# LSTM and Fourier feed-forward layer on 8 cores: recurrence ahead of the spectrum's folding, G and M made amid step 2

## What was changed

The queue loads w and u ahead of the spectrum and the basis, x of steps 1 and 2 between the pieces of w, and each half of a weight signals its own arrival. On TensorE the second x is turned after the first part and not within it, and G and M move from ahead of step 1 into the x parts behind step 2's h parts: G after gate C, M after gate F. The spectrum is folded in place in its landing buffers in steps 1 and 2 on VectorE, and G_lo, the unfolding of M and x2 of step 0 come behind h of step 2. x2 of steps 0 to 3 and the feed-forward of steps 0 to 2 run one or two steps later (in steps 3 to 5). The first x is rounded by VectorE, not ScalarE. x of steps 5 to 7 has buffers of its own, in the place of the basis, and is loaded when M is done. x2 of step 0 is turned by DMA, and the bank of some of step 0's gates is another.

The core of the diff:

```diff
             def load_x(t):
-                if t >= X_RING:
-                    sp.wait_ge(out_ready["pool"], t - X_RING + 1)
+                if t > X_FIRST:
+                    sp.wait_ge(m_done, KC)
                 sp.dma_start(x_at[t], x[t]).then_inc(x_loaded[t], 16)
...
             load_x(0)
-            load(("w", C))
+            load_piece(("w", C), 0)
+            load_piece(("w", C), 1)
             load_x(1)
+            load_piece(("w", C), 2)
+            load_piece(("w", C), 3)
             load(("w", I))
+            load_x(2)
             load(("w", O))
+            load(("w", F))
+            load(("u", C))
+            load(("u", I))
+            write_blocks("x", 2)
+            load(("u", F))
+            load(("u", O))
+            read_blocks("x", 2)
+            load_x(3)
             load_spectrum(0)
-            sp.dma_start(edge[0:1], spectrum_edge).then_inc(edge_loaded, 16)
-            load(("w", F))
             load_spectrum(1)
+            write_blocks("h", 1)
+            read_blocks("h", 1)
             sp.dma_start(t_hi_raw[:], basis_hi).then_inc(basis_hi_loaded, 16)
             sp.dma_start(t_lo_raw[:], basis_lo).then_inc(basis_lo_loaded, 16)
-            load(("u", C))
-            load_x(2)
-            load(("u", I))
-            load(("u", F))
-            load_x(3)
-            load(("u", O))
-            write_blocks("x", 2)
-            read_blocks("x", 2)
-            sp.wait_ge(m_done, KC)
+            load_edge()
+            load_x(4)
+            write_blocks("x", 3)
+            read_blocks("x", 3)
             sp.dma_start(ffn_bias_all[:], ffn_bias.partition_broadcast(P)).then_inc(ffn_bias_loaded, 16)
...
+            def make_g():
+
+                pe.wait_ge(t_hi_ready, 1)
+                pe.wait_ge(t_lo_ready, 1)
+                for j in G_ORDER:
+                    g_chunks(j, (OPENING, 0))
+                for j in G_ORDER:
+                    g_chunks(j, (1, KC - 1)).then_inc(g_done, 1)
+
+            def make_m():
+
+                for pair in (G_ORDER[:2], G_ORDER[2:]):
+                    for d in pair:
+                        m_chunks(d, (OPENING, 0))
+                    for d in pair:
...
+            spread_bias(I)
+            spread_bias(F)
             first_x_part()
+            turn_x(1)
+            spread_bias(O)
             x_part(1, C)
             x_part(0, I)
+            x_part(1, I)
             x_part(0, O)
-            x_part(1, I)
-            x_part(1, F)
...
+            x_part(1, F)
             for t in range(1, T):
-                h_part(t, C)
-                h_part(t, I)
-                h_part(t, F)
-                if 2 < t <= T - LATE:
-                    feed_forward(t - 1)
-                h_part(t, O)
+                for g in (C, I, F, O):
+                    h_part(t, g)
                 if t < T - 1:
                     x_part(t + 1, C)
                     if t == 2:
-                        feed_forward(t - 1)
+                        make_g()
                     x_part(t + 1, I)
                     x_part(t + 1, F)
-                    if t == 1:
-                        turn_x2(0)
+                    if t == 2:
+                        make_m()
+                    if 0 <= t - 3 < EARLY_Y:
+                        feed_forward(t - 3)
...
-                if n == KC - 1:
-                    weights_hi(("u", O))
-                m_hi_part(n)
             x_hi(2)
-            gate(1, C)
-            seed(2, C)
+            weights_hi(("u", F))
             for t in range(1, T):
-                if t > 1:
-                    gate(t, C)
-                    seed(t + 1, C)
+                if t == 2:
+                    act.wait_ge(basis_hi_loaded, 16)
+                    act.copy(t_hi[:], t_hi_raw[:]).then_inc(t_hi_ready, 1)
+                    act.wait_ge(basis_lo_loaded, 16)
+                    act.copy(t_lo[:], t_lo_raw[:]).then_inc(t_lo_ready, 1)
+                gate(t, C)
+                seed(t + 1, C)
                 if 1 < t < T - 1:
                     x_hi(t + 1)
+                if t == 1:
+                    weights_hi(("u", O))
+                if t == 2:
+                    f_hi_part(2)
+                    f_hi_part(3)
+                if t == 4:
...
                     h_hi(t)
-                if t <= 2:
-                    y_norm(t - 1)
-                    seed_y(t)
+                if t == 1:
+                    f_hi_part(0)
+                    f_hi_part(1)
+                if t == 2:
+                    for j in G_ORDER:
+                        g_hi_part(j)
+                    m_sin_part(0)
+                    for n in range(KC):
+                        if n + 1 < KC:
+                            m_sin_part(n + 1)
...
+            def fold_rows(r):
+
+                real, real_back, imag, imag_back = (stage[r][:, n, :] for n in range(KC))
                 dve.wait_ge(spectrum_loaded[r], 16)
                 if r > 0:
-                    dve.wait_ge(cols_folded, 3 * (2 * r - 1))
-                dve.tensor_add(rows[0][:], place[:, 0:KC:2, :], place[:, 1:KC:2, :]).then_inc(rows_summed, 1)
...
-
-            def col_fold(n):
+                    dve.wait_ge(cols_folded, 3)
+                dve.tensor_add(real_sum[:], real, real_back).then_inc(rows_summed, 1)
+                dve.tensor_sub(real_back, real_back, real).then_inc(rows_differed, 1)
+                dve.wait_ge(rows_summed, 2 * r + 1)
+                dve.wait_ge(rows_differed, 2 * r + 1)
+                dve.tensor_add(real, imag, imag_back).then_inc(rows_summed, 1)
...
             x_norm(0)
+            first_x_hi()
+            x_lo(0)
...
             weights_lo(("w", I))
-            weights_lo(("w", O))
-            row_sums(0)
-            row_differences(0)
+            x_stats(2)
             cell_ic(0)
-            col_fold(0)
-            col_fold(1)
-            weights_lo(("w", F))
-            cell_h(0)
-            f_lo_part(0)
-            f_lo_part(1)
-            row_sums(1)
-            h_lo(0)
-            row_differences(1)
-            col_fold(2)
-            col_fold(3)
-            f_lo_part(2)
-            f_lo_part(3)
-            weights_lo(("u", C))
-            x_stats(2)
-            for j in G_ORDER:
-                g_lo_part(j)
             x_norm(2)
             turn_blocks("x", 2)
+            weights_lo(("w", O))
+            weight_lo(("w", F), 0)
+            cell_h(0)
+            weight_lo(("w", F), 1)
+            weight_lo(("u", C), 0)
+            h_lo(0)
+            weight_lo(("u", C), 1)
             weights_lo(("u", I))
-            m_unfold(0)
-            m_lo_part(0)
-            m_unfold(1)
-            weight_lo(("u", F), 0)
-            m_lo_part(1)
-            m_unfold(2)
-            weight_lo(("u", F), 1)
-            m_lo_part(2)
-            m_unfold(3)
-            m_lo_part(3)
+            h_stats(0)
+            x_lo(2)
+            weights_lo(("u", F))
             weights_lo(("u", O))
-            x_lo(2)
-            h_stats(0)
             for t in range(1, T):
                 last = t == T - 1
                 if 1 < t < T - 1:
                     x_lo(t + 1)
+                if t == 2:
+                    fold_rows(1)
+                    fold_columns(2)
+                    fold_columns(3)
+                if t == 4:
+                    x2_lo_part(2)
+                    x2_part(3)
+                    turn_blocks("x2", 3)
                 cell_ic(t)
-                if t >= 2:
+                if t == 2:
+                    f_lo_part(2)
+                    f_lo_part(3)
+                if t == 3:
+                    x2_lo_part(0)
+                    x2_part(1)
+                    turn_blocks("x2", 1)
+                if t > 4:
...
-                    turn_blocks("x2", t)
+                    if t > 3:
+                        x2_part(t)
+                        turn_blocks("x2", t)
                     if t > 1:
                         h_lo(t)
-                    if t <= 2:
-                        y_stats(t - 1)
-                        y_offsets(t - 1)
+                    if t == 1:
+                        fold_columns(0)
+                        f_lo_part(0)
+                        fold_columns(1)
+                        f_lo_part(1)
+                    if t == 2:
+                        for j in G_ORDER:
+                            g_lo_part(j)
+                        m_unfold(0)
+                        for n in range(KC):
+                            if n + 1 < KC:
```

More of the change, by code:

```diff
@@ L63, in h_count, with last_x_part @@
         return 4 * (t - 1) + g + 1
+    def last_x_part(t):
+        return max(x_count(t, g) for g in gates_of(t))
     def bank_of(t, g):
-        return F if (t, g) == (0, C) else g
+        return {C: F, I: Y_BANK, O: X2_BANK}[g] if t == 0 else g
     def read_before(t, g):
-        if t == 0 or (t, g) == (1, C):
-            return None
-        return (C, 1) if (t, g) == (1, F) else (g, t - 1 if g == F else t)
```

(167 more changed lines are left out.)

131 lines of the change are left out of this document (43 added, 88 removed).

## The program it belongs to

```python
# L0_attn_input_seq: (8, 1024, 512); w, u: (512, 2048); w_freq: (512, 512), complex
def _lstm(input_seq, w, u, bias):
    x_proj = jnp.einsum('sbi,ih->sbh', input_seq, w) + bias
    def step(carry, xp_t):
        h_prev, c_prev = carry
        g = xp_t + h_prev @ u
        gates = jax.nn.sigmoid(g[:, :3 * H])
        c_cand = jnp.tanh(g[:, 3 * H:])
        ig, fg, og = (gates[:, :H], gates[:, H:2 * H], gates[:, 2 * H:])
        c = fg * c_prev + ig * c_cand
        h = og * jnp.tanh(c)
        return ((h, c), h)
...
def _L0_ffn_ref(x, w_freq_real, w_freq_imag, bias):
    w = jax.lax.complex(w_freq_real, w_freq_imag)
    y = jnp.real(jnp.fft.ifft(jnp.fft.fft(x, axis=-1) @ w, axis=-1))
    return y + bias
...
x = x + _layernorm(lstm(_layernorm(x), w, u, bias))
x = x + _layernorm(ffn(_layernorm(x), w_freq_real, w_freq_imag, ffn_bias))
```

## Baseline

| | before |
|---|---|
| time, median of 3 | 228.15 us |
| time of the profiled execution | 228.17 us |
| span of its slowest core (core 4) | 226.4 us |
| TensorE (PE) busy | 212.5 us, 94% |
| VectorE (DVE) busy | 143.5 us, 63% |
| ScalarE (ACT) busy | 93.5 us, 41% |
| last x part of step 1 ends | 34.95 us |
| G and M begin, and end | about 36.2 and 53.51 us |
| TensorE idle for the second x to be turned | 1.9 us, up to 15.60 us |
| what the 16 DMA engines move, 10 to 40 us | 308 to 354 GB/s |

### Its profile

The page is one execution under the profiler, slowest core; times in us unless marked ns, Lnnn a source line. Parts: engine busy times, 40 slices in busy tenths (PEclk is TensorE's granted clock), DMA queues, the critical chain, the costliest instruction groups (busy, mean ns, idle before and its releaser), DMA issues.

```text
span 226.4 us, 2760 instructions; the slowest of 8 cores (223.0 to 226.4 us)
## 1 busy us (share of the span) xinstructions
PE 212.5 (94%) x946; PEld 174.1 (77%) x946; DVE 143.5 (63%) x298; ACT 93.5 (41%) x152; POOL 33.8 (15%) x55
## 2 busy tenths in 40 slices
PE   5969999599999999999999999999999999999980
PEld 4648887598888888888888888888888888888870
DVE  3448896998895865790449625933592367036985
ACT  3649782918950228214632165006501641135140
POOL 4010000000032311313004200400040001001253
PEclk9988999969999999999999999999999999999997
DMA  4999999434002041146302360341025002300023
GB/s 100 291 325 341 323 330 338 122 151 127 17 0 87 5 139 50 49 138 153 127 0 90 116 166 3 93 156 29 0 85 177 21 27 68 96 0 0 0 93 139
DMA packets 20424, 25.89 MB, mean 114 GB/s; under 512 B 1973, under 2 KB 11445, under 8 KB 20154
## 3 DMA queue, kind: packets, MB, share of 16 engines
q1 hardware_dynamic: 20114, 25.44, 35.1%
q10 hardware_dynamic: 296, 0.27, 0.4%
HBM read 18.89 MB, written 6.82 MB: 114 GB/s over the span
## 4 chain that ended last, share of the span: by engine, by line
PE 83%; DVE 7%; DMA 4%; ACT 1%; SPq 1%; issue 1%; POOL 1%; DVEq 0%
PE psum L484 79%; DMA x_tile<-x 4%; PE psum L556 1%; PE psum L558 1%; PE psum L451 1%; PE psum L557 1%; DVE u_lo_c L991 1%; SPq L396 1%; DVE y_late L1087 1%; DVE y_late L1109 1%; DVE x_bn L932 1%; POOL y_rstd L1290 0%; ACT u_hi_c L706 0%; POOL x_rstd L1290 0%; DVE y_offset L1081 0%
## 5 line engine op out<-in xcount | busy, mean ns | idle before, releaser
L1290 POOL TENSOR_TENSOR x_rstd<-x_ve,minus_half 128x1 f32<-128x1 f32 x16 | 13.7, 859 | 55.2 <-DVE x_ve L936 55.2
L1290 POOL TENSOR_TENSOR h_rstd<-h_ve,minus_half 128x1 f32<-128x1 f32 x8 | 4.8, 598 | 105.7 <-DVE h_ve L936 105.7
L982 DVE TENSOR_TENSOR left_lo<-xn,left_hi 128x512 fp32r<-128x512 f32 x6 | 4.1, 691 | 24.1 <-ACT left_hi L724 24.1
L765 ACT COPY psum<-bias_all 128x512 f32<-128x512 f32 x28 | 16.5, 591 | 0.9
L484 PE MATMUL psum<-w_hi,left_hi 128*128 128x512 f32 x60 | 16.6, 394 | 0.0
L484 PE MATMUL psum<-w_hi,left_lo 128*128 128x512 f32 x60 | 16.5, 391 | 0.0
L484 PE MATMUL psum<-w_lo,left_hi 128*128 128x512 f32 x60 | 16.2, 392 | 0.0
L732 ACT CAST left_hi<-gate_c 128x512 fp32r<-128x512 f32 x6 | 3.7, 622 | 30.2 <-DMA gate_c<-blocks_h 30.2
L484 PE MATMUL psum<-u_hi,left_hi 128*128 128x512 f32 x56 | 15.2, 393 | 0.0
L484 PE MATMUL psum<-u_lo,left_hi 128*128 128x512 f32 x56 | 15.1, 392 | 0.0
L484 PE MATMUL psum<-u_hi,left_lo 128*128 128x512 f32 x56 | 15.1, 392 | 0.0
(11 more groups left out here) (170 smaller groups left out, 504.4 us busy)
## 6 DMA issues: line engine op xcount, KB each, us to landing
w_lo_raw<-w SPq DMA_DIRECT2D x2, 1024.0 KB, 15.6
stage<-spectrum SPq DMA_DIRECT2D x2, 1024.0 KB, 17.7
u_lo_raw<-u SPq DMA_DIRECT2D x2, 1024.0 KB, 19.3
x_tile<-x SPq DMA_DIRECT2D x7, 256.0 KB, 4.3
xn<-blocks_x SPq DMA_DIRECT2D x24, 64.0 KB, 2.2
blocks_h<-gate_io SPq DMA_DIRECT2D x6, 256.0 KB, 2.0
gate_c<-blocks_h SPq DMA_DIRECT2D x24, 64.0 KB, 2.0
blocks_x<-xn SPq DMA_DIRECT2D x6, 256.0 KB, 2.0
```

The costliest lines, as they stand in the source:

```text
L765: act.copy(psum[:, bank_of(t, g), :], bias_all[:, g, :]).then_inc(seeded[bank_of(t, g)], 1)
L982: dve.tensor_sub(*lo_views(left_lo[side], left_hi[side], "x", t)).then_inc(x_lo_ready, 1)
L1290: pool.tensor_tensor(r[:, t, :], ve[:, t, :], minus_half[:], ALU.pow).then_inc(ready, 1)
```

## Expected

TensorE was taken to set the time, its matmuls alone from 53.51 to about 214 us. The sum 228.15 - 5 - 5.5 + 3.5 = 221.15 us, with a last 1 us offset, gave 221.0 us, range 216.5 to 226.5.

## On the chip

Slower: a run takes 3.9% more time than it did.

The changed kernel is slower: ratio to before 1.0388 with a 95% interval of 1.0314 to 1.0462, about 9 us. The forecast was 221.0 us.

The account below looks back on a forecast made before the run.

Parts of the forecast that it names:

- the start: Start of the kernel, steps 0 and 1: the seven x parts done near 30 us instead of 34.95, minus 5 us.
- G and M amid step 2: G and M moved among step 2's x parts: lost 5 us go, minus 5.5 us, if VectorE brings g_lo in time.
- The strongest rival: VectorE, folding ahead of step 2's cell, brings h and g_lo late; TensorE halves its clock; about 230 us, chance 0.05.
- The stall in step 1: Step 1: u for F and O only just there, x of step 2 converted first; TensorE waits about 3.5 us.

## Looking back

### Why the prediction was wrong

**The main cause.** The changed kernel is about 9 us slower than before mainly because ScalarE and VectorE, which in these traces take their work in program order, were given two tiles ahead of urgent ones, each tile still on its way through DRAM: h of step 2 ahead of G, and x of step 2 ahead of the weights u of gates F and O. With G ahead of h on both engines 6.8 us of it went, the ratio to before falling from 1.0388 to 1.0088. With x of step 2 behind u of gates F and O on both engines 4.2 us went, to 1.0202. With both, and whole weights per DMA, which by themselves changed nothing (1.0403), the kernel took 225.98 us, 0.9917 of before. What then still lacks to the forecast is the start.

**The wait ahead of M: the step that failed.** The prediction said that G and M amid step 2 would give back 5.5 us, "if VectorE brings g_lo in time", and that a count of VectorE's queue had that within 1 us. The count left out what ScalarE and VectorE themselves wait for. On core 0 G was in PSUM at 78.3 us, but ScalarE idled from 77.8 to 85.0 us for h of step 2, VectorE made the remainder of h next and began that of G (g_lo) only at 86.24 us, and TensorE waited 3.2 us (2.8 to 3.6 us on the six undisturbed cores). The price was mostly more than the wait. On core 3 it was 3.3 us idle, M in 8.43 us and not in the 6.9 that it takes at full clock, and afterwards matmuls 233.3 ns apart and not 228.9 (516 in 120.40 us there, in 118.12 us on core 0), another 2.3 us: together 7.1 us. On core 2 it was 2.8 us and nothing else. The kernel with G ahead of h took 6.8 us less. So on core 3 this term was not minus 5.5 us but about plus 2.4: before, on core 4, G and M together took 18.4 us from 35.14, of which 4.7 were lost; after, 7.1 were. The 4.7 were also all that there was to win: undisturbed, G and M take 13.7 us and not the 12 of the prediction.

**The strongest rival was near it.** The prediction's way to a slower kernel was that VectorE, with the fold of the spectrum ahead of its work on step 2, brings h and G's remainder late by several microseconds, that TensorE's clock is halved after each wait, and that the time is then about 230 us. G's remainder did come late and the clock did halve on five of the six undisturbed cores, but not through the fold, which stayed in place in the run that took the wait away; and the time was above that rival's too. It had a chance of 0.05 and deserved far more: the same wait, 1.8 us for g_lo with the clock at half behind it, stood in the profile of before.

**The stall in step 1: right.** The prediction set 3.5 us against the gains, because u of gates F and O is only just there and ScalarE converts x of step 2, turned through DMA behind them, before it converts u of F. The h parts of step 1 took 13.1 to 15.0 us on the undisturbed cores and not 11.15, so 2.0 to 3.9 us were lost. Of the two reasons it is the second that held: on core 0 u of F had landed at 33.3 us, and ScalarE stood idle for 5.05 us for x of step 2 and came to it at 39.27 us. With that order undone the h parts took 11.15 us on every core and the time fell by 4.2 us. So the prediction knew this order of work and priced it; it did not ask the same of G and h, one step later.

**The start: mis-sized, and the second step that failed.** Forecast 30 us for the end of the x parts of steps 0 and 1, minus 5. Measured 33.9 us on core 0 and 38.95 us on core 3, against 34.95 on core 4 before. The prediction names the wait of 1.9 us for the second x and a clock of 0.66 in 15 to 20 us; on that core this was half clock for 3.4 us, worth 1.7 us, and the two together give 31.3 us and not 30. It took for granted that nothing else would hold the start. In the changed kernel nearly all of the first part runs at half clock on every core, 0.43 us a product. On the three cores that waited 1.3 to 2.3 us for the last quarter of the first w the full clock came at 22 to 24 us, and on the three that waited 0.4 us or less at 14 to 16. Four blank products in that gap, added to the kernel with both orders undone, brought it to 13.0 to 15.8 us on all cores, and the h parts of step 1 to 33.6 to 34.9 us, where they had begun at up to 37.9 us; the time fell only from 225.98 to 225.51 us, which is within the noise. The start is also what lacks to the forecast once both waits are gone: the prediction's terms without its stall give 217.65 us, the kernel took 225.98 us, and its slowest core began the h parts at 37.9 us and not at 30. The Trainium skill, "TensorE: Matmul & The Clock Gate", Part 1, has the array start at half clock and fall back to it after idling, full clock coming only after sustained work; the trace agrees, with products 0.43 us apart up to 14.5 us on core 0, and on the same core a granted clock of 0.50 from 88 to 93 us, behind the 3.2 us of idle ahead of M.

**The sum, on core 3.** Against core 4 before, the start is 4.0 us later, step 1's h parts are 3.7 us longer, and G and M lose 2.4 us more: 10.1 us, where the spans differ by 9.2 (235.6 and 226.4). The two orders of work thus cost 3.7 and 7.1 us on this core, the move of G and M won back the 4.7 lost there before, and the start's 4.0 us come on top. So against the forecast the start and the move of G and M missed by like amounts, 9.0 and 7.9 us, and the stall by next to nothing.

**One core is not eight.** The sum was made on one core's rows. The time is that of the slowest of eight, and the change made them differ: the h parts of step 1 begin between 32.9 and 38.8 us on the undisturbed cores, while before they began between 50.4 and 53.3.

### What to carry to other kernels

When work is moved in a kernel with in-order engines, walk each engine's program and ask of every instruction what it waits for, and what urgent work stands behind it: one wait of 7 us on ScalarE, busy for only 38% of the span, cost this kernel more than the whole move could give. Put a conversion of data that returns from DRAM behind everything that is ready sooner, and do it on every engine that handles the tile. When loads are put in another order, put the engines' work in the same order. And price an idle stretch of TensorE above its length, since the half clock behind it took up to 2.7 us more here (none on core 2), and take the slowest core's start and not the best one's.

### What the runs showed of the hardware

- Matmuls of 128x512 at a granted clock of 1.00 stood either 228.9 or 233.3 ns apart, for the rest of the execution. The slower spacing was seen on 11 of the 22 undisturbed cores of the three kernels in which TensorE waited some 3 us ahead of M, on none of 8 before (from step 3 on) and on 1 of 32 of the four kernels without that wait. What sets it stays open; it is worth 2.3 us.
- With each weight in two DMAs of 512 KB a core moved 254 to 299 GB/s from 10 to 20 us in the changed kernel and 268 to 318 in two others (mean of the three 285); with one of 1 MB 296 to 330 in four kernels (mean 313). In this kernel that made no difference to the time.
- The same wait of TensorE had different prices on different cores of one execution: behind the wait ahead of M of the changed kernel, M took 6.90 us on core 2 (2.8 us idle), 8.42 to 8.44 us on cores 1, 3 and 7 (3.1 to 3.6 us) and 9.51 to 9.60 us on cores 0 and 6 (3.2 us).
- The clock row of a page of the profile shows 1.00 before the first record of a core. On core 3 it does so up to 23.6 us, while the products' distance of 0.43 us shows half clock; the count of products in a window is the safer reading.
